# Recommender tower: another order of products, transposes and layers for four batch tiles

**Trace summary.** The page is one execution under the profiler, slowest core; times in us unless marked ns, Lnnn a source line. Parts: engine busy times, 40 slices in busy tenths (PEclk is TensorE's granted clock), DMA queues, the critical chain, the costliest instruction groups (busy, mean ns, idle before and its releaser), DMA issues.

```text
span 116.9 us, 2731 instructions
## 1 busy us (share of the span) xinstructions
PE 106.6 (91%) x1054; PEld 89.1 (76%) x1054; DVE 78.5 (67%) x188; ACT 69.2 (59%) x170; POOL 69.6 (60%) x82
## 2 busy tenths in 40 slices
PE   4989999999999999999989159959999989999993
PEld 4755767786867677689979059959799869999991
DVE  5599999996999999953596300890199613099312
ACT  7386969799999798362594020870158431299021
POOL 3777777776776776777677677677677600000000
PEclk9999999999999999999999985999999999999999
DMA  3999999994347221212122122122121100000000
GB/s 62 307 290 241 250 285 240 221 246 145 97 119 238 77 75 45 50 52 60 50 56 56 45 63 55 45 60 58 45 69 49 45 22 0 6 8 0 0 0 1
DMA packets 5080, 11.21 MB, mean 96 GB/s; under 512 B 1806, under 2 KB 2326, under 8 KB 5019
## 3 DMA queue, kind: packets, MB, share of 16 engines
q1 hardware_dynamic: 2762, 6.32, 20.5%
q0 software_dynamic: 2304, 4.72, 16.0%
HBM read 11.03 MB, written 0.00 MB: 94 GB/s over the span
## 4 chain that ended last, share of the span: by engine, by line
POOL 41%; PE 29%; issue 14%; DVE 10%; DMA 4%
POOL vecs L308 41%; PE gram L542 9%; PE mlp L579 7%; DVE Wdb L341 4%; DVE Z L341 4%; PE tp L565 3%; PE mlp L565 3%; DMA vecs<-in_tbl_dram,ids_all 2%; PE tp L530 2%; DMA ids_all<-in_ids_dram 2%; PE tp L517 2%; PE mlp L587 1%; DVE vecsT L326 1%; PE mlp L557 1%; PE tp L557 1%
## 5 line engine op out<-in xcount | busy, mean ns | idle before, releaser
L308 POOL DMA_INDIRECT vecs<-in_tbl_dram,ids_all x72 | 68.5, 952 | 22.9 <-issue 21.6
L399 DVE TENSOR_SCALAR onehot<-gram,row_no 125x512 fp32r<-125x512 f32 x49 | 33.0, 743 | 0.9 <-PE gram L606 0.9
L542 PE MATMUL gram<-vecsT 128*64 128x54 f32 x512 | 18.4, 235 | 1.2 <-DVE vecsT L326 1.2
L542 PEld LDWEIGHTS gram<-vecsT 128*64 128x64 f32 x512 | 17.2, 149 | 2.7 <-DVE vecsT L326 1.5
L635 PE MATMUL mlp<-onehot,tab_hi 125*128 125x512 f32 x66 | 17.4, 399 | 0.4 <-DVE onehot L399 0.3
L341 DVE COPY Wdb<-gram 32x64 f32<-32x64 f32 (+4 forms) x40 | 10.2, 256 | 11.2 <-PE gram L542 10.6
L326 ACT COPY vecsT<-tp 128x128 f32<-128x128 f32 (+3 forms) x22 | 9.8, 507 | 13.0 <-PE tp L530 12.9
L644 PE MATMUL mlp<-onehot,tab_lo 125*128 125x512 f32 x66 | 17.2, 402 | 0.1
L635 PEld LDWEIGHTS mlp<-onehot,tab_hi 125*128 125x128 f32 x66 | 12.3, 188 | 4.7 <-DVE onehot L399 1.9
L644 PEld LDWEIGHTS mlp<-onehot,tab_lo 125*128 125x128 f32 x66 | 11.8, 188 | 4.7 <-DVE tab_lo L403 1.9
L530 PE MATMUL tp<-ident,vecs 128*128 128x128 f32 x72 | 10.9, 276 | 4.3 <-DMA vecs<-in_tbl_dram,ids_all 4.3
(11 more groups left out here) (62 smaller groups left out, 109.4 us busy)
## 6 DMA issues: line engine op xcount, KB each, us to landing
table<-in_tbl_dram SPq DMA_DIRECT2D x7, 448.0 KB
vecs<-in_tbl_dram,ids_all POOLq DMA_INDIRECT x72, 3.4
table<-in_tbl_dram SPq DMA_DIRECT2D x1, 560.0 KB
W2s<-in_W_top_dram SPq DMA_DIRECT2D x1, 512.0 KB, 9.6
Wz<-in_W_top_dram SPq DMA_DIRECT2D x25, 16.0 KB
table<-in_tbl_dram SPq DMA_DIRECT2D x7, 52.0 KB
dense_sb<-in_r_dense_features_dram SPq DMA_DIRECT2D x1, 256.0 KB, 3.9
Wda<-in_W_top_dram SPq DMA_DIRECT2D x1, 256.0 KB, 9.8
```

The costliest lines, as they stand in the source:

```text
L308: nc.gpsimd.indirect_dma_start(vecs[:, t % SLOTS, AT[v], :], None, tables[v - 1], bass.IndirectOffsetOnAxis(ids_all[:, t, v - 1:v], 0)).th ...
L399: nc.vector.tensor_scalar(onehot[:, u % 2, r, :], wanted_dve, row_no[RS[u]][0:KP, r:r + 1], None, ALU.is_equal).then_inc(onehot_dve, 1)
L542: last = nc.tensor.matmul(gram[CT * i:CT * (i + 1), m // MB, o:o + GC], vecsT[:, t, b:b + SM, :].rearrange("d b v -> d (b v)"), vecsT[:, t ...
```

**Starting point.**

| | us |
|---|---|
| median of 3 runs | 118.83 (118.64 to 119.39) |
| the profiled execution, its own time | 118.92 |
| its span in the trace | 116.9 |
| TensorE matmul busy | 106.6 (91%) |
| VectorE, ScalarE, GpSimd busy | 78.5, 69.2, 69.6 |
| mean granted TensorE clock | 0.985 |

**Computes.**

```python
# 26 embedding lookups, B = 512, D = 128
e = jnp.stack([tbl_0[ids[:, 0]], ..., tbl_25[ids[:, 25]]], axis=1)
sd = jnp.einsum('bfd,bd->bf', e, dense)              # dense x each table row
ss = jnp.einsum('bfd,bgd->bfg', e, e)
pairs = ss[:, iu, ju]                                # upper triangle of 26 x 26
z = jnp.concatenate([dense, sd, pairs], axis=1)
h = jnp.concatenate([z, dense], axis=1)              # 512 x 607
h = jnp.maximum(h @ W_top1 + b_top1, 0.0)            # 607 -> 512
h = jnp.maximum(h @ W_top2 + b_top2, 0.0)            # 512 -> 256
y = h @ W_top3                                       # 256 -> 1
```

**Modification.** Tile 1's products become one run; tile 2's groups 2 and 3 are transposed behind the pair part of tile 0's layer 1, and its groups 4 and 5 behind layer 2 of tile 0; tile 2's products become one run behind layer 3 of tile 0. Tile 3's transposes are spread between the layers of tiles 1 and 2, and layers 2 and 3 of tile 2 stand ahead of tile 3's products. The matmuls of `idle`, whose results nobody reads, are 13 in place of 8. `l3_acc` is one place in `mlp` for all tiles, with one more wait for it. VectorE and ScalarE follow the same order.

```diff
--- before.py
+++ after.py
@@ -137,11 +137,10 @@
         wanted_dve, wanted_act = gram[0:KP, 0, :], gram[0:KP, 1, :]
         passed = [gram[0:KP, 2 + n, :].rearrange("p (r d) -> p r d", d=D) for n in range(2)]
 
-
         l1_acc = [[(tp if t == NT - 1 else mlp)[:, n // 2, n % 2 * P:(n % 2 + 1) * P] for n in range(N1T)]
                   for t in range(NT)]
         l2_acc = [mlp[:, e, 2 * P:3 * P] for e in range(2)]
-        l3_acc = [gram[0:1, 0, 0:P] if t == NT - 2 else mlp[0:1, 0, 3 * P:4 * P] for t in range(NT)]
+        l3_acc = mlp[0:1, 0, 3 * P:4 * P]
 
         dense_loaded = sem("dense_loaded")
         gathered = [[sem(f"gathered{t}_{g}") for g in range(NG)] for t in range(NT)]
@@ -202,7 +201,6 @@
 
 
 
-
         M1, M2 = 3 * NM // 8, 3 * NM // 4
 
         def wz_parts():
@@ -411,29 +409,30 @@
             def layer3(t):
                 dve.wait_ge(l3_full, t + 1)
                 nc.vector.tensor_copy(y[:, :, t].rearrange("o (m j) -> o j m", j=GS),
-                                      l3_acc[t].rearrange("o (j m) -> o j m", j=GS)).then_inc(y_copied, 1)
+                                      l3_acc.rearrange("o (j m) -> o j m", j=GS)).then_inc(y_copied, 1)
 
             transposes(1, range(NG))
             products(0)
-            transposes(2, [0, 2])
+            transposes(2, [0])
             products(1)
+            layer1(0)
+            transposes(2, [2])
+            layer2(0)
             transposes(2, [4])
-            layer1(0)
-            layer2(0)
             layer3(0)
-            transposes(3, [0])
             products(2)
             layer1(1)
+            transposes(3, [0])
+            layer2(1)
             transposes(3, [2])
-            layer2(1)
             layer3(1)
+            layer1(2)
+            layer2(2)
             transposes(3, [4])
-            layer1(2)
+            layer3(2)
             products(3)
-            layer2(2)
             layer1(3)
             layer2(3)
-            layer3(2)
             layer3(3)
 
         @block.scalar
@@ -493,19 +492,21 @@
 
             transposes(1, range(NG))
             products(0)
-            transposes(2, [1, 3])
+            transposes(2, [1])
             products(1)
+            layer1(0)
+            transposes(2, [3])
+            layer2(0)
             transposes(2, [5])
-            layer1(0)
-            layer2(0)
             products(2)
             layer1(1)
             transposes(3, [1])
             layer2(1)
-            transposes(3, [3, 5])
             layer1(2)
+            transposes(3, [3])
+            layer2(2)
+            transposes(3, [5])
             products(3)
-            layer2(2)
             layer1(3)
             layer2(3)
 
@@ -570,6 +571,8 @@
             def layer2(t):
 
 
+                if t == NT - 1:
+                    pe.wait_ge(y_copied, t)
                 for e in range(2):
                     pe.wait_ge(*((h2_ready[e], t) if t == NT - 1 else (h1_ready[e], t + 1)))
                 for half in range(2):
@@ -584,7 +587,7 @@
             def layer3(t):
                 for e in range(N2T):
                     pe.wait_ge(h2_ready[e], t + 1)
-                    last = nc.tensor.matmul(l3_acc[t], cols[:, N1T + N2T + e:N1T + N2T + e + 1],
+                    last = nc.tensor.matmul(l3_acc, cols[:, N1T + N2T + e:N1T + N2T + e + 1],
                                             h2[t % 2][:, e, :], start=(e == 0), stop=(e == N2T - 1))
                 last.then_inc(l3_full, 1)
 
@@ -663,36 +666,32 @@
             layer1_dense(0)
             transposes(2, [0, 1])
             idle(mlp[:, 1, :], 12)
-            products(1, 0, M1)
-            transposes(2, [2, 3])
-            products(1, M1, NM)
+            products(1, 0, NM)
             pe.wait_ge(wz_loaded, 16 * len(wz_parts()))
             pe.wait_ge(w2_loaded, 16)
             layer1_pairs(0, range(N1T))
+            transposes(2, [2, 3])
+            layer2(0)
             transposes(2, [4, 5])
-            products(2, 0, M1)
-            layer2(0)
-            products(2, M1, M2)
             layer3(0)
-            transposes(3, [0])
-            products(2, M2, NM)
+            products(2, 0, NM)
             layer1_dense(1)
             layer1_pairs(1, range(N1T))
-            transposes(3, [1, 2])
+            transposes(3, [0, 1])
             layer2(1)
-            transposes(3, [3])
+            transposes(3, [2])
             layer3(1)
             layer1_dense(2)
-            layer1_pairs(2, [0, 1])
+            layer1_pairs(2, range(N1T))
+            transposes(3, [3])
+            layer2(2)
             transposes(3, [4, 5])
-            layer1_pairs(2, [2, 3])
+            layer3(2)
             products(3, 0, NM)
             layer1_dense(3)
-            layer2(2)
-            idle(tp[:, 1, :], 8)
+            idle(tp[:, 1, :], 13)
             layer1_pairs(3, range(N1T))
             layer2(3)
-            layer3(2)
             layer3(3)
```

**Estimate beforehand.** Ahead of the last products TensorE was taken to bound the kernel, then copies of tile 3's pairs. Removing 6.7 us and adding 2.5 and 1.2 nets 3.0 us: 115.8 us, range 115.1 to 116.9.

**Outcome.** Run time went down by 2.7%.

| | before | changed |
|---|---|---|
| median, us | 119.11 (118.64 to 119.51, 4 runs) | 115.72 (115.52 to 116.34, 4 runs) |
| ratio | | 0.9725, interval 0.9667 to 0.9784 |
| span of the profiled run, us | 116.9 | 114.3 |
| its own time, us | 118.92 | 116.34 |
| mean granted TensorE clock | 0.985 | 1.0 |

The kernel became 2.7% faster. In the comparisons of the experiments the kernel before took 116.94 us in one of 13 runs and 118.42 to 119.34 us in the others; the medians count all 13, the ratios only the five nearest the fastest, so the ratios lie nearer to 1.

What follows compares the result with a forecast made beforehand.

Steps and rivals of the forecast that it cites:

- the hole: TensorE's idle time before tile 2's fourth gather group: tile 0's pair multiplication (3.8 us) fills it, ending near 70.0 us.
- The clock's share: 80 products behind the gather wait take 4.09 us at mean clock 0.64, 2.5 us at full clock: 1.6 us removed.
- wait for the gather, gone: TensorE's idle time until tile 2's fourth gather group lands: 3.90 us removed.
- products at low clock, gone: The 80 products behind the gather wait run at full clock: 1.6 us removed.
- wait for tile 2's last copies, gone: TensorE's further wait for tile 2's last copies: 1.22 us removed.
- layers 2 and 3 of tile 2, added: Ahead of tile 3's products on TensorE: layer 2, 1.95 us, and layer 3, about 0.55, added; 2.5 in the sum.
- new waits: Tile 0's layer 2 waits about 0.9 us for VectorE, tile 2's dense part about 0.3 us more for y(1): 1.2.
- The end moved with the products: From tile 3's products, near 97.0 instead of 99.95 us, VectorE's 6.10 us of pair copies set the end and move along.
- The way to slower: Short new waits or small transposes bring the clock to 0.64 over some 8 us: 4.5 lost, 120.3 us; slower 0.04.

**Why the prediction was right, and where its sum was not exact.**

The prediction was 115.8 us, and the kernel took 115.72 us (119.11 before in the same comparison). The mechanism held; that the number is met to 0.1 us is luck. Single runs of the changed kernel differ by 0.8 us (115.52 to 116.34), the gain was forecast as 3.0 us from 118.83 and came out as 3.4 us here and 2.8 us in a second comparison, and two errors of the sum cancel.

**The main cause: the hole is filled, and the clock stays up.** Before, TensorE stood idle for 3.90 us until tile 2's fourth gather group had landed, and then made 80 records of products at half clock in 4.09 us. The change puts 3.84 us of tile 0's pair multiplication, which was ready, into that hole. With only this part of the change, that is tile 1's products in one run, the pair multiplication directly behind them, and then tile 2's remaining transposes, the kernel took 116.15 us against 118.82: 2.7 us of the gain. TensorE then waited 0.85 us for tile 3's fourth gather group, and 1.14 and 0.70 us for copies of tile 2; the changed kernel has none of these three waits. What the rest of the change gives, tile 2's products in one run and tile 3's transposes later, was not tried by itself.

**The clock's share was sized rightly.** The prediction took it as 1.6 us. With 16 matmuls of useless work in the old wait and nothing else changed, the clock stayed at 1.00, the 80 records took 2.54 us, and from the end of the wait to tile 3's products it took 29.83 us instead of 31.40: 1.57 us. The median fell from 118.82 to 117.60 us. In the kernel before the clock was 1.00 through the wait, 0.74 on average from 69 to 70 us, when TensorE worked again, and 0.50 in the two microseconds after that. That an engine kept waiting for a transfer finds its clock low afterwards is also in the Trainium skill, "TensorE: Matmul & The Clock Gate", section "Loop structure matters more than you think": its bad example is a loop in which a long wait for a DMA makes the matmuls behind it run cold. The trace agrees, though the fall came about 0.9 us after the work had begun again: 0.50 behind the 3.90 us wait, 1.00 with the wait filled.

**The large terms were named rightly; a gain that was missed and waits that were sized too small cancel.** The stretch from tile 1's products to tile 3's was forecast to shrink by 3.0 us and shrank by 3.19 (37.50 to 34.31; 34.33 in a second trace). Term by term:

| term, us | predicted | measured |
|---|---|---|
| wait for the gather, gone | 3.90 | 3.90 |
| products at low clock, gone | 1.6 | 1.57 |
| wait for tile 2's last copies, gone | 1.22 | 1.22 |
| products in one run instead of two or three | none | 0.43 |
| layers 2 and 3 of tile 2, added | -2.5 | -2.39 |
| new waits | -1.2 | -1.68 |
| sum | 3.0 | 3.05 |

Layer 2 of tile 2 took 1.86 us from its start to that of the next operation (94.19 to 96.05), its layer 3 0.53 us. The missed gain is read from start to start: a whole run of products takes 3.87 us until the next operation starts (62.46 to 66.33), tile 1's two pieces at full clock took 1.54 + 2.47 us, tile 2's three pieces 1.54 + 1.54 + 1.08, so 0.14 + 0.29 us more. The new waits were undersized: layer 2 of tile 0 waited 0.94 us for VectorE's ReLU (0.9 forecast), and the dense part of tile 2 0.67 us for the copy of y instead of 0.45 (0.3 more forecast, 0.22 measured). What was left out are 0.33 us ahead of layer 2 of tile 2 and 0.17 us ahead of each of two runs of products, less 0.15 us that an old wait gave up. The last 0.14 us of the 3.19 are not assigned.

**The end moved with the products, as forecast, though the copies did not set it before.** VectorE's copies of tile 3's pairs ended at 105.72 instead of 108.17 us, and the pair multiplication started at 105.78, 0.33 us after TensorE's filler had ended: in the changed kernel the copies set the end. The prediction took the copies to set it before as well. There the pair multiplication started at 108.39 us, 0.22 us after the copies' end, without a wait and directly behind TensorE's filler, so TensorE's own work came last. From the start of tile 3's products to the end of the span it was 16.95 us before, and 17.07 and 16.81 us in two traces of the changed kernel. The longer of these has 4.22 us instead of 3.94 for tile 3's products, at a granted clock of 1.00; why is open.

**Moving tile 2's layers ahead is a price, not a gain.** The prediction charged it 2.5 us and waits. On the kernel before, with only that made (layers 2 and 3 of tile 2 ahead of tile 3's products, the longer filler behind them), the time rose from 118.82 to 122.30 us. In the changed kernel, with those layers back behind tile 3's products, where TensorE waits for the copies of pairs anyway, the time was 114.89 us against 115.80 side by side. So part of what the first part of the change gives is spent again, about 0.9 us in the medians and 1.5 us of the stretch. It is less than 2.5 us because layer 2 covers two waits of 0.67 us for ScalarE's copies of tile 3's last groups, and because layer 2 behind the products makes TensorE's own work there 0.17 us longer than the copies' path.

**The way to slower did not happen.** The clock was to fall in the short new waits. The longest was 0.94 us (0.96 in a second trace), the granted clock was 1.00 over the whole stretch, and the mean over the whole run was 0.999 or more in all eight runs of the changed kernel.

Left open: what kept the clock up in two runs of the kernel before. It took 116.94 us in one run of 13 and 116.88 us in one of seven on another chip, with a mean granted clock of 1.0, and 118.36 to 119.47 us at 0.985 or 0.971 in the other 18. So the clock stayed up in these two, but neither has a trace, and they are also 0.5 us faster than the fastest of the ten runs with the filler, whose clock was 1.0 as well; the reason was not found.

**What to carry to other kernels.**

A wait that shows as 3.9 us on an engine can cost 5.5, as here: look at the granted clock behind it, and count the work there at full clock before sizing a fix. Fill the wait with work whose inputs are already there, here a multiplication of the previous tile, and then follow the later waits one by one, since the same engine now comes early to the next gather (0.85 us of waiting with the first part alone). Keep work that the end does not wait for in the shadow of the copies that set the end; moving 2.4 us of it ahead of them cost between 0.9 us, where it also covered waits, and 3.5 us, where it brought waits of its own.

**What the runs showed of the hardware that was not expected.**

The stretch of low clock differs in place and length between traces of the same wait. In the kernel before it lay behind 3.90 us of idle time; in the kernel with tile 2's layers moved ahead, whose order of work is the same up to there, the wait was 2.92 us and the clock fell within it and stayed low longer. Windows of the kernel before:

```profile
68.00:69.00 1.00, 0.45 (x4) 0.42 (x4) 0.00 (x0) 0.00 (x0) 0.69 (x2) 1.00 0.22 53
...
71.00:72.00 1.00, 1.00 (x25) 1.00 (x24) 0.00 (x0) 0.00 (x0) 0.84 (x1) 0.50 0.24 66
...
73.00:74.00 1.00, 1.00 (x15) 0.94 (x12) 0.72 (x3) 0.73 (x3) 0.69 (x2) 1.00 0.20 49
```

And of the kernel with only tile 2's layers moved ahead:

```profile
67.00:68.00 1.00, 0.00 (x0) 0.00 (x0) 0.00 (x0) 0.00 (x0) 0.69 (x2) 0.78 0.25 66
...
73.00:74.00 1.00, 1.00 (x15) 0.90 (x13) 0.30 (x2) 0.30 (x2) 0.92 (x1) 0.50 0.26 66
...
74.00:75.00 1.00, 1.00 (x9) 1.00 (x9) 0.94 (x4) 0.95 (x4) 0.77 (x1) 0.80 0.26 66
```

The second and third numbers are PE and PEld busy, the number behind POOL's brackets is the clock. In the first kernel the clock was full again by 73 us; in the second it was still 0.50 up to 74 us, and the pair multiplication there took 4.22 us instead of 3.84. The runs without a trace fit this. The kernel before took 116.88 and 116.94 us in two runs at a mean clock of 1.0, 118.36 to 118.91 us in twelve at 0.985, and 119.17 to 119.47 us in six at 0.971. With only tile 2's layers moved ahead it took 121.76 and 121.77 us at 0.986, and 122.83 and 122.84 us at 0.972. The clock is not the only source of scatter: with tile 2's layers put back in the changed kernel eight runs took 114.04 to 115.44 us, all at 1.0. Nor does a lower mean always cost time: with only the first part of the change two runs at 0.985 took as long (116.09 and 116.15 us) as two at 1.0 (116.15 and 116.16 us); where the clock was low in them was not seen.

The busy row does not show any of this: it reads 1.00 at either clock. The Trainium skill, "Trainium Kernel Development and Optimization", section "Performance Expectations", calls matmul busy time "a bad metric for how close a kernel is to roofline". The page's reason is that matmuls are pipelined. The trace agrees that the measure misleads, by a second way: the busy share was 1.00 in the window from 70 to 71 us of the kernel before, at half clock.
